# A graph attention layer with experts: all gathers of rows in the second block, and the second chunk's chain of steps behind the first norm

## The edit

The first block issues no gathers any more and prepares one set of indices instead of three. GpSimd's loop in the second block starts with the two halves of chunk 0, and its wait on the logits before it overwrites an index buffer is one chunk stricter for odd halves. In chunk 0 (c < LATE = 1) no engine does steps of chunk 1 between the slots: TensorE sums all 24 slots, then comes the first norm and routing, and only then do all three engines run chunk 1's chain, its one-hot matrices and its first weighings. From chunk 1 on the interleaving is as before. ScalarE's loop over chunks is split at another place, with chunks 0 to 2 ahead of it.

```diff
--- before.py
+++ after.py
@@ -368,16 +368,11 @@
                         residual(g)
 
                     eng.wait_ge(s_tv, SB)
-                    for q in range(3):
-                        eng.tensor_copy(ir2[:, q, :], el_idx[:, q * HALF:(q + 1) * HALF]).then_inc(s_ir2, 1)
-                    eng.wait_ge(s_ir2, 3)
+                    eng.tensor_copy(ir2[:, 0, :], el_idx[:, 0:HALF]).then_inc(s_ir2, 1)
+                    eng.wait_ge(s_ir2, 1)
                     eng.wait_ge(s_fe, 16 * EARLY)
                     for b in range(2):
                         eng.wait_ge(s_fs[b], 16 * (NW // 2) + (48 if b == (NW - 1) % 2 else 0))
-                    for j in range(C):
-                        eng.indirect_dma_start(G_first[:, j, :], None, feat_rows,
-                                               bass.IndirectOffsetOnAxis(ap=ir2[:, j // HALF, j % HALF:j % HALF + 1],
-                                                                         axis=0)).then_inc(s_gs[0], 16)
 
                 @block.scalar
                 def _(eng):
@@ -913,6 +908,7 @@
             KW = 35
             YA = J * X + 1
             TURNS = NC // DEPTH
+            LATE = 1
             s_xl = sem("residual_loaded")
             USED = 4
             WV = 4
@@ -949,7 +945,7 @@
                         eng.wait_ge(s_ir2, m + 1)
                         eng.wait_ge(s_use, m * HALF + HALF)
 
-                        eng.wait_ge(s_e1, i * DEPTH + q // 2)
+                        eng.wait_ge(s_e1, i * DEPTH + (q + 1) // 2)
 
                         eng.tensor_tensor(ir2[:, (q + 1) % QUADS, :], el_idx[:, bass.ds((m + 1) * HALF, HALF)],
                                           zero_i[:, :], ALU.add).then_inc(s_ir2, 1)
@@ -959,7 +955,7 @@
                                .then_inc(s_gs[q // 2], 16)
 
 
-                    for q in range(2, QUADS):
+                    for q in range(QUADS):
                         half(0, q)
                     with eng.Fori(1, TURNS) as i:
                         for q in range(QUADS):
@@ -1157,11 +1153,14 @@
                                     add_slot(b, 2 * q + 2, at, False, False)
                             if q == 9 and not last:
                                 load_cells(c + 1)
-                            if q % 3 == 2 and not last:
+                            if q % 3 == 2 and not last and c >= LATE:
                                 steps[q // 3](c + 1)
                         eng.reg_add(cell, cell, 1)
                         if b != DEPTH - 1:
                             pairs(eng, done, now & 31, window)
+                        if c < LATE:
+                            for st in steps:
+                                st(c + 1)
 
                     load_cells(0)
                     for st in steps:
@@ -1242,7 +1241,7 @@
                                 eng.activation(second[:, :, 0], second[:, :, 0], ACT.Exp, bias=zrow[:, 0:1])\
                                    .then_inc(s_ex, 1)
 
-                    def chunk(c, b, last=False):
+                    def chunk(c, b, last=False, late=False):
                         now = eng.value_load(chunk_cells[0:1, bass.ds(c, 1)], min_val=0, max_val=2 ** (CP2 + 5) - 1)
                         fresh = now >> 5
                         eng.reg_add(win_of, win_of, fresh & 1)
@@ -1266,7 +1265,7 @@
                                     copy_cell(c, q)
                                     eng.reg_add(win_of, win_of, 1)
                                     eng.reg_add(to, win_of, 2)
-                            if last:
+                            if last or late:
                                 continue
                             if q == 8:
                                 rescale(c + 1)
@@ -1275,15 +1274,18 @@
                         copy_cell(c, CP2)
                         if b != DEPTH - 1:
                             pairs(eng, done, now & 31, window)
+                        if late:
+                            rescale(c + 1)
+                            weights(c + 1, (b + 1) % DEPTH)
 
                     breaks(0)
                     rescale(0)
                     weights(0, 0)
+                    for b in range(DEPTH):
+                        chunk(b, b, late=b < LATE)
                     with eng.Fori(0, TURNS // 2) as i:
                         for b in range(2 * DEPTH):
-                            chunk(i * (2 * DEPTH) + b, b % DEPTH)
-                    for b in range(DEPTH):
-                        chunk((TURNS - 1) * DEPTH + b, b)
+                            chunk(i * (2 * DEPTH) + DEPTH + b, b % DEPTH)
                     chunk(NC - 1, 0, True)
                     last_pairs(eng, done, window)
                     window(NV)
@@ -1506,20 +1508,20 @@
 
                     def chunk(c, b, i, last=False):
                         ahead = c + 1, (b + 1) % DEPTH, i + (b + 1) // DEPTH
-                        if not last:
+                        early = not last and c >= LATE
+                        if early:
                             logits(*ahead)
                         places(c, 2)
                         weigh(c, b, 3)
                         places(c, 3)
-                        if not last:
+                        if early:
                             row_maxima(*ahead)
                         places(c, 4)
                         places(c, 5)
                         info = eng.value_load(chunk_info[0:1, bass.ds(c, 1)], min_val=0, max_val=2 ** 15 - 1)
-                        if not last:
+                        if early:
                             carries(*ahead)
                             shifted(*ahead)
-                        if not last:
                             for q in range(2):
                                 places(c + 1, q)
                             weigh(c + 1, (b + 1) % DEPTH, 0)
@@ -1539,11 +1541,18 @@
                         eng.wait_ge(s_mg, c * 3 + 5)
                         eng.tensor_tensor(acc, acc, hacc[:, STAGE:STAGE + 1, :], ALU.add).then_inc(s_mg, 1)
                         eng.wait_ge(s_mg, c * 3 + 6)
-                        if not last:
+                        if early:
                             for q in range(1, 3):
                                 weigh(c + 1, (b + 1) % DEPTH, q)
                         if b != DEPTH - 1:
                             pairs(eng, done, (info >> 5) & 31, window)
+                        if c < LATE:
+                            for st in steps:
+                                st(*ahead)
+                            for q in range(2):
+                                places(c + 1, q)
+                            for q in range(3):
+                                weigh(c + 1, (b + 1) % DEPTH, q)
 
                     for q in range(2):
                         places(0, q)
```

## What the kernel has to compute

```python
# 1: x = x + gnn(layernorm(x)); E = 60000, 8 relations, 4 heads of 64
feat_all = einsum('ni,rhid->rnhd', inputs, conv_weights)
feat_src_e = feat_all[edge_type, edge_src]
el = sum(feat_src_e * attn_l[edge_type], -1)
er = sum(feat_all[edge_type, edge_dst] * attn_r[edge_type], -1)
e = leaky_relu(el + er, 0.2)
ex = exp(e - segment_max(e, edge_dst)[edge_dst])
alpha = ex / segment_sum(ex, edge_dst)[edge_dst]
h = segment_sum(alpha[..., None] * feat_src_e, edge_dst) + h_bias
# 2: x = x + moe(layernorm(x))
rw, re = top_k(softmax(tokens @ router_w.T), 2)     # rw scaled to a sum of 1
out = tokens
for e in range(8):
    out = out + combine[:, e:e+1] * (gelu(tokens @ w1[e] + b1[e]) @ w2[e] + b2[e])
```

## The kernel as it stood

| what | value |
|---|---|
| time, median of 3 runs (lowest to highest) | 1160.71 us (1160.01 to 1163.14) |
| the profiled execution: time, span | 1160.79 us, 1159.0 us |
| TensorE matmuls busy | 1019.3 us (88%) |
| VectorE, ScalarE, GpSimd busy | 783.2, 493.0, 594.4 us (68%, 43%, 51%) |
| mean granted clock of TensorE | 0.953 of full speed |
| TensorE before the turn of chunk 0's logits (L1040), 333.10 us | idle 47.48 us |
| TensorE before the turn of chunk 1's logits (L1040), 356.74 us | idle 5.24 us, released by VectorE's logits |
| TensorE before the first norm's turn (L1116), 380.73 us | idle 11.76 us, released by VectorE's norm |
| TensorE before the turn of chunk 4's logits (L1040), 455.71 us | idle 0.81 us, released by VectorE's logits |

### Profiler output for the unedited kernel

How to read it: one execution, slowest core, us unless ns; L and a number is a source line. 1 busy time by engine, 2 the same in 40 slices (tenths; PEclk the granted TensorE clock), 3 DMA queues, 4 the chain that set the end, 5 groups by cost and what they waited for, 6 DMA issues and landing times.

```text
span 1159.0 us, 20589 instructions
## 1 busy us (share of the span) xinstructions
PE 1019.3 (88%) x4654; PEld 747.5 (64%) x4654; DVE 783.2 (68%) x2139; ACT 493.0 (43%) x1472; POOL 594.4 (51%) x610
## 2 busy tenths in 40 slices
PE   7798999998015798999899899989998998999898
PEld 3355455554003585878587777868786886878687
DVE  5947499998055657676767676686768668676452
ACT  5355422222021435355543545363555536354432
POOL 1123000000767777777877677767768777750000
PEclk9899999999557799999999999999999999999999
DMA  8655667765383434344344334333433433380000
GB/s 291 178 175 183 194 231 245 259 233 215 106 245 100 112 103 112 100 113 122 93 114 109 95 89 123 100 95 99 115 107 85 126 95 105 95 101 12 4 10 6
DMA packets 74368, 147.60 MB, mean 127 GB/s; under 512 B 23257, under 2 KB 47999, under 8 KB 70895
## 3 DMA queue, kind: packets, MB, share of 16 engines
q0 software_dynamic: 25664, 71.30, 24.2%
q1 hardware_dynamic: 34127, 42.60, 11.6%
q10 hardware_dynamic: 14432, 31.95, 7.8%
HBM read 105.77 MB, written 40.05 MB: 126 GB/s over the span
## 4 chain that ended last, share of the span: by engine, by line
PE 62%; issue 4%; POOL 3%; DVE 1%; ACT 1%; DMA 0%; ACTq 0%; DVEq 0%; POOLq 0%
PE psh L1033 21%; PE ph L1073 19%; PE py L1087 18%; POOL G_second L957 3%; PE psW L1107 1%; PE psW L1123 1%; PE psW L1116 1%; PE psS L1053 1%; DVE G_first L1394 1%; ACT G_first L1259 1%; ACT G_second L1259 1%; DMA G_second<-node_rows,ir 0%; PE psW L1102 0%; PE psS L1040 0%; PE psS L1062 0%
## 5 line engine op out<-in xcount | busy, mean ns | idle before, releaser
L515 PE MATMUL psf<-wsb,xnT 128*128 128x512 f32 x480 | 235.9, 619 | 0.0
L1073 PE MATMUL ph<-hacc,w1s 128*128 (+1 forms) x960 | 228.4, 383 | 4.5 <-issue 4.4
L1087 PE MATMUL py<-w2s,hT 128*128 128x256 f32 x960 | 224.3, 379 | 0.0
L1417 DVE SCALAR_TENSOR_TENSOR xo<-py,comb,xo 128x256 f32 (+1 forms) x240 | 105.3, 479 | 170.3 <-PE py L1087 164.3
L957 POOL DMA_INDIRECT G_third<-node_rows,ir x168 | 194.8, 1159 | 49.4 <-issue 47.9
L1227 ACT ACTIVATE hT<-ph,b1s 128x256 f32<-128x256 f32 x240 | 100.5, 469 | 237.1 <-PE ph L1073 237.1
L1073 PEld LDWEIGHTS ph<-hacc,w1s 128*128 128x128 f32 x960 | 176.7, 190 | 34.5 <-issue 12.9
L1087 PEld LDWEIGHTS py<-w2s,hT 128*128 128x128 f32 x960 | 182.4, 190 | 24.8
L957 POOL DMA_INDIRECT G_first<-node_rows,ir x168 | 170.6, 1015 | 49.1 <-issue 45.4
L957 POOL DMA_INDIRECT G_second<-node_rows,ir x168 | 169.0, 1006 | 49.4 <-issue 46.9
L460 ACT COPY fsb<-psf 128x512 f32<-128x512 f32 x120 | 70.3, 586 | 149.6 <-PE psf L515 148.9
(11 more groups left out here) (248 smaller groups left out, 1230.0 us busy)
## 6 DMA issues: line engine op xcount, KB each, us to landing
node_rows<-fsb ACTq DMA_DIRECT2D x24, 1040.0 KB, 4.7
dlb<-slot_targets SPq DMA_DIRECT2D x33, 512.0 KB, 4.1
node_rows<-fsb ACTq DMA_DIRECT2D x5, 1024.0 KB, 6.2
residual_rows<-xt SPq DMA_DIRECT2D x5, 768.0 KB, 4.6
xin<-residual_rows SPq DMA_DIRECT2D x15, 256.0 KB, 3.5
out_dram<-xo SPq DMA_DIRECT2D x14, 256.0 KB
xt<-in_x_dram SPq DMA_DIRECT2D x4, 768.0 KB, 6.4
G_first<-node_rows,ir POOLq DMA_INDIRECT x192
```

Source lines behind the costliest of these rows:

```text
L515: mm = eng.matmul(feature_bank(t, c)[:, :], xnT[:, t % TR, k, :], wsb[:, k, 2 * c:2 * c + 2, :].rearrange("p r d -> p (r d)"), start=(k == ...
L1073: mm = eng.matmul(ph[e % 2][:, hh * J * P:(hh + 1) * J * P] .rearrange("p (j n) -> p j n", j=J), w1s[:, k, e, hh * P:(hh + 1) * P], hacc[: ...
L1087: mm = eng.matmul(py[e % 2][:, j * D:(j + 1) * D], hT[:, e % 2, hh, j, :], w2s[:, hh, e, :], start=(hh == 0), stop=(hh == KD - 1))
L1417: eng.scalar_tensor_tensor(acc, py[e % 2][:, j * D:(j + 1) * D], comb[:, bass.ds(r * J + j, 1), e], acc, ALU.mult, ALU.add).then_inc(s_ya, 1)
```

## On the chip

Change in run time: -0.27%.

The kernel after took 1159.57 us (median of 20 runs, 1154.55 to 1163.68), beside 1162.88 us (1160.01 to 1167.94) for 20 runs of the kernel before. The ratio is 0.9973, with a 95% interval of 0.9961 to 0.9986: some 3 us faster, in size within 0.3%. The prediction was 1161.0 us, 0.3 us above the time of before that it had, so no gain; the time of after lies in its range, and its size in the class within 0.3% that it thought likeliest, but it forecast no change and the time fell clear of the noise.

A forecast was written before the change was run, and what follows sets the result against it. Gathers bound the second block's start, later TensorE; chunk 0's 12 us are waited away. Left were +0.6 us of gathers, perhaps a microsecond less of ScalarE waits, and noise: 1161.0 us, range 1156 to 1167.

The forecast's parts named there:

- the class within 0.3%: Whole kernel: the time after stays within 0.3% of before, chance 0.63, beside faster 0.15 and slower 0.22.
- as long as the switch costs the same: Between the blocks: the switch still takes 4.2 us, beginning at 288.7, so chunk 1's gathers start 0.6 us later.
- a shorter switch: Between the two blocks: a switch under 4.2 us would save 1 to 2 us at most before the next limit.
- what bounds the start of the second block: Start of second block: both kernels wait for chunk 2's gathers, now at about 390.3, so chunk 0's 12 us are waited away.
- the pace of the slots: TensorE, chunk 0 in the second block: its 24 slots run from about 336.3 to near 356.
- strongest way to slower: Second block: chunk 0 costs 8 us more, chunk 1's bare chain ends behind the gathers, time about 1167 us; slower 0.22.
- a colder start of chunk 0: Chunk 0 in the second block: colder TensorE, one possible source of the 8 us extra in the slower case.

## Looking back

### Why the prediction was wrong

**The cause of the gain.** The time fell because GpSimd issues no gathers any more shortly before the switch between the two blocks. With 24 of them at the end of the first block, the second began 3.24 us after the last one's end. With none, it began 3.02 us after the issue of the last feature store, where in the kernel before GpSimd could start its first gather 2.81 us after that issue: the switch added about 0.2 us. The instruction that holds it is on record: GpSimd's DRAIN at the end of the first block ended 3.0 us after the last gather in the kernel before, over 30 us after every other engine's, and took 0.48 us in the kernel after. So the first gather of chunk 1 is issued 34.54 us after the last feature store instead of 36.77, with 24 gathers ahead of it in both. With the gathers moved and the old interleaving kept, the kernel took 1158.63 us, ratio 0.9971 (0.9956 to 0.9986), the same as the whole change (0.9973, 0.9961 to 0.9986). With the reordering alone (chunk 0's gathers back in the first block, chunk 1's chain still behind the first norm), it took 1165.52 us, ratio 1.0022 (1.0004 to 1.0040), so no part of the gain is shown to be the reordering's. With both changes and a single gather put back ahead of the switch, the gain was gone: 1163.15 us, ratio 0.9998 (0.9982 to 1.0014).

**The step that failed: "as long as the switch costs the same".** The prediction read 4.2 us from the end of the last early gather to the first one of the second block and took them as the price of a switch; then it let the switch begin 30 us earlier at that price, and got chunk 1's gathers 0.6 us later than before. They came 2.23 us earlier (36.77 - 34.54). It did name a shorter switch, but put what it saves at 1 to 2 us, and left it out of the sum. That the time still lay in its range of 1156 to 1167 us says little, as that range is 11 us wide and the gain 3. The profile of before held a warning: from the last early gather's end (317.54 + 0.95) to the second block (321.73) no engine had anything to do, and the only one that had just been at work was GpSimd. GpSimd's DRAIN row, which ended at 321.5, said so outright. A gap after an engine's last work may belong to that work and not to what comes next.

**What the gap is.** Not a wait for the rows to land: when GpSimd waited for the landing first (1.82 us) and then did 4.14 us of small memsets, the second block still began 2.88 us after the last memset. It is a price that GpSimd pays at the end of the block, 2.35 us from the gather's end with one gather, 2.75 with twelve, 3.24 with 24. Once the rows have landed its DRAIN takes 2.432 us, the same with the memsets as without them, against 0.477 in the kernel after. What the DRAIN does in that time stays open. So does why the kernel after doesn't pay, whose first block has five indirect DMAs of its own much earlier (the last at 89.1 us), and whether other work than gathers, shortly before the end, would cost the same: in that kernel GpSimd had stood idle for 174 us, and no run puts other work alone there.

**Right: what bounds the start of the second block.** The prediction said that both kernels wait for chunk 2's rows, so that the microseconds won in chunk 0 are waited away. TensorE waited 7.58 us there in the kernel after. With the old interleaving and the gathers moved it waited 16.03 us amid chunk 0's slots and 0.79 at chunk 2, and the first window's experts began within 0.3 us of the same time (113.09 and 113.37 us after the last store). The stream of gathers sets the pace here, so an earlier stream is worth about its shift, and more slots summed early were worth nothing.

**A size that was off: the pace of the slots.** Chunk 0's 24 slots were to take nearly 20 us (336.3 to 356). They took 13.38 us for 48 matmuls, 0.28 us each, and ended at 344.4, 59.8 us after the last feature store, where 70 had been forecast; of these 10 us some 6 are the pace, and some 4 the start, which came earlier by the shorter switch above all. The faster pace stood in the profile of before:

```profile
L1033 PE MATMUL psh<-G_first,OH x96: 382/383/795, 345.2 to 466.1; 128*128 128x260 f32 x96
...
362.25 2.82 PE L1033 MATMUL psh<-G_first,OH 128*128 128x260 f32 x12
```

One such matmul takes 383 ns from start to end (the median in the first row), but twelve follow one another in 2.82 us, 0.235 us each, as neighbours overlap: the count over the time gives the pace. So there was more room than forecast: chunk 1's slots were to begin 96.3 us after the last store (382.2), and began 86.7 us after it (371.27). The clock shows in it too (columns: window, length, PE busy, PEld busy, granted clock, DMA share, GB/s; the slots' matmuls of the kernel after):

```profile
331.00:334.00 3.00, 3.00 (x7) 2.19 (x8) 0.50 0.26 78
334.00:337.00 3.00, 3.00 (x11) 2.40 (x10) 0.63 0.34 89
337.00:340.00 3.00, 3.00 (x15) 2.62 (x14) 1.00 0.35 92
```

At half the clock (0.50, the 1.2 GHz level) some 7 matmuls fall in 3 us, at full clock (1.00, 2.4 GHz) 15. The Trainium skill's page "TensorE: Matmul & The Clock Gate", section "Part 1: The HAM clock gate", has the clock pass at just these two levels; the trace agrees: 0.63 is a mean over a stretch in which it rose, 0.50 up to 336 us and 1.00 from 336.5.

**The way to slower that didn't come.** The prediction's strongest way to slower was a chunk 0 that takes 8 us more, with chunk 1's bare chain behind the landing of chunk 2's rows. Chunk 0 was done 10 us ahead of the forecast. Even with the early start lost (the reordering alone), when chunk 1's slots began at 387.48, TensorE reached the first experts 1.1 us earlier than before, counted from the last store.

**Overlooked: the reordering costs clock.** The prediction gave the reordering no price in the clock beyond a colder start of chunk 0. Now the norm and the bare chain follow each other with TensorE mostly idle (busy 5.05 of the 24.5 us from 346.5 to 371.0 in the kernel after), and the granted clock is 0.50 from 346.5 to 377.2, so that chunk 1's first 14 matmuls take 6.24 us; with the gathers moved and the old interleaving kept they take 4.94. Over all runs the mean granted clock is 0.949 with the whole change (20 runs) and 0.9545 with the gathers moved alone (12), 0.947 with the reordering alone (12) and 0.953 before (35). The two kernels with the gathers moved still take the same time within the noise, so what this costs with them is not shown; without the moved gathers the reordering was 0.2% slower, and the clock is the likely reason, beside a wait for chunk 4's rows that is 1.2 us longer (1.97 instead of 0.81).

**The rest of the gain.** The shift at the switch is 2.23 us; the measured gain is 3.1 us for the change (0.0027 of 1162.88) and 3.4 for the gathers alone, with about 1.5 us of uncertainty either way. The profiled executions differ by more, 4.9 us from the last store to the end, but that of after is the fastest of 20. In them the 48 gathers of chunks 1 and 2 and their landing took 66.97 us before, 65.29 after, 65.85 with the gathers moved alone, with fewer of them slowed: 8 before with 4.9 us in excess of 0.95, 5 after with 3.1. They are slowed beside VectorE's long operations: over the whole kernel after, 49 of the 62 gathers that began during an operation of L1396 took over 1 us, and none of the 187 that began with VectorE idle. In its timeline:

```profile
329.32 3.50 DVE L1396 TENSOR_TENSOR G_first<-G_first 128x1024 f32<-128x1024 f32 x3 [1.31 <-ACT G_first L1210]
...
330.40 0.96 POOL L953 DMA_INDIRECT G_second<-node_rows,ir  x1 [0.30 <-issue]
...
331.67 1.97 POOL L953 DMA_INDIRECT G_second<-node_rows,ir  x1 [0.30 <-issue]
...
333.34 1.22 DVE L1396 TENSOR_TENSOR G_first<-G_first 128x1024 f32<-128x1024 f32 x1
...
333.94 1.43 POOL L953 DMA_INDIRECT G_second<-node_rows,ir  x1 [0.30 <-issue]
```

The Trainium skill ("SBUF — State Buffer", section "Who interferes with whom") has VectorE and GpSimd share a pair of ports under an exclusive lock, and says that a VectorE instruction with two SBUF inputs contends with GpSimd's reads, but infers that writing descriptors doesn't suffer from it. The trace agrees with the contention (1.97 and 1.43 us instead of 0.95), though not every gather beside such an operation is slowed (0.96 at 330.40). For the last part the measurement speaks against the page, since these VectorE rows are tensor_tensor operations with both inputs in SBUF and the GpSimd rows are gathers, and the measurement decides. Whether this one microsecond belongs to the change or to the execution was not settled: one profile for each kernel is too little.

### What to carry to other kernels

Price a move across a switch of blocks from a gap only after asking which engine's last work the gap belongs to; in this kernel, gathers issued on GpSimd just before a block's end held back all engines by 2.3 to 3.2 us, and one was nearly as dear as 24. Each engine's DRAIN on the block's line shows which one holds the switch. Where a stream of gathers sets the pace, count from a fixed event ahead of it to its first element and add nothing for what the other engines win. Take the pace of matmuls from their number in a stretch, not from the mean length of one.

### What the runs showed of the hardware that was not expected

- Ending a block on GpSimd soon after gathers took 2.35 us (1 gather), 2.75 (12) and 3.24 (24) from the last gather's end, and still 2.88 us when their rows had landed and 4.14 us of other work had followed.
- GpSimd's DRAIN at the end of the first block took 0.477 us with no gathers near, and 2.432 us with 24 whose rows had landed, with 4.14 us of memsets in between or without. At the end of the second block, with all rows landed, it took 5.94 us behind 504 gathers and 7.90 behind 528, beside TensorE's last work, where it held nothing up.
- The last gather's rows had landed 1.82 us after its row on GpSimd ended.
- A later stream of gathers costs about its shift: 1.46 us later than in the kernel before (GpSimd waiting for the landing before the switch), the ratio was 1.0021 (1.0001 to 1.0042), and 5.6 us later (with the memsets too) one time was 6.6 us above that of the kernel before beside it.
